# Attention: where the two empty places stand in the rotation of the work banks

**Profile.** The page is one execution under the profiler, slowest core; times in us unless marked ns, Lnnn a source line. Parts: engine busy times, 40 slices in busy tenths (PEclk is TensorE's granted clock), DMA queues, the critical chain, the costliest instruction groups (busy, mean ns, idle before and its releaser), DMA issues. The chain is left out here.

```text
span 2259.4 us, 65085 instructions
## 1 busy us (share of the span) xinstructions
PE 2070.6 (92%) x28676; PEld 1738.4 (77%) x28676; DVE 1453.5 (64%) x2619; ACT 1249.6 (55%) x1680; POOL 747.9 (33%) x571
## 2 busy tenths in 40 slices
PE   7999999999999999999999999688699998599993
PEld 5899999988888999999999998543133337599993
DVE  6555665555565565565565563536788874788885
ACT  3455555545555555555555555168799981366661
POOL 3232322222222222222222220000899962255551
PEclk9899999999999999999999999899899998699997
DMA  3111111111111111111111110214875530766663
GB/s 117 38 43 49 41 43 49 41 42 42 45 43 37 49 41 43 49 41 43 49 41 43 49 34 8 66 56 157 233 177 141 144 85 30 232 219 217 226 234 126
DMA packets 131138, 195.41 MB, mean 86 GB/s; under 512 B 18116, under 2 KB 109252, under 8 KB 130696
## 3 DMA queue, kind: packets, MB, share of 16 engines
q1 hardware_dynamic: 121832, 174.98, 25.8%
q0 software_dynamic: 4416, 12.06, 1.6%
q10 hardware_dynamic: 4608, 4.20, 0.6%
HBM read 159.61 MB, written 31.59 MB: 85 GB/s over the span
## 5 line engine op out<-in xcount | busy, mean ns | idle before, releaser
L560 DVE TENSOR_REDUCE max_part<-work 128x1 f32<-128x384 f32 (+1 forms) x1024 | 538.7, 570 | 304.0 <-PE work L692 278.5
L627 ACT ACTIVATE probs<-scores 128x1024 f32<-128x1024 f32 (+1 forms) x416 | 426.1, 1026 | 243.2 <-PE scores L717 222.2
L235 POOL TENSOR_TENSOR ctx_lo<-ctx_whole,ctx_hi 128x768 fp32r<-128x768 f32 (+1 forms) x128 | 232.2, 1815 | 787.4 <-DVE ctx_hi L229 787.4
L1343 POOL TENSOR_TENSOR decay<-steps_in,xn 128x1024 f32<-128x1024 f32 x126 | 243.7, 1964 | 132.9 <-POOLq L951 116.3
L555 DVE SCALAR_TENSOR_TENSOR keys_lo<-work,bk,keys_hi 128x384 fp32r<-128x384 f32 (+1 forms) x256 | 162.7, 635 | 156.4 <-ACT keys_hi L602 156.4
L602 ACT ACTIVATE keys_hi<-work,bk 128x384 fp32r<-128x384 f32 (+1 forms) x256 | 152.5, 596 | 180.2 <-PE work L672 180.2
L711 PE MATMUL scores<-q_hi,keys_hi 64*128 64x256 f32 (+1 forms) x1664 | 247.8, 288 | 2.9 <-issue 1.7
L711 PE MATMUL scores<-q_lo,keys_hi 64*128 64x256 f32 (+1 forms) x1664 | 239.6, 278 | 1.5 <-issue 1.5
L711 PE MATMUL scores<-q_hi,keys_lo 64*128 64x256 f32 (+1 forms) x1664 | 238.8, 278 | 0.0
L682 PE MATMUL work<-wv_hi,ctx_hi 128*128 128x256 f32 (+1 forms) x832 | 235.7, 283 | 1.9
L682 PE MATMUL work<-wv_hi,ctx_lo 128*128 128x256 f32 (+1 forms) x832 | 233.5, 281 | 0.0
(11 more groups left out here) (233 smaller groups left out, 4598.2 us busy)
## 6 DMA issues: line engine op xcount, KB each, us to landing
xs<-in_w_T SPq DMA_DIRECT2D x46, 1024.0 KB, 6.9
ctx_whole<-in_ctx_T SPq DMA_DIRECT2D x96, 384.0 KB, 3.2
steps_in<-scratch_results SPq DMA_DIRECT2D x256, 128.0 KB, 2.7
ctx_whole<-in_ctx_T SPq DMA_DIRECT2D x32, 449.0 KB, 3.8
scratch_results<-steps SPq DMA_DIRECT2D x16, 512.0 KB, 2.6
scratch_mixed<-mixed ACTq DMA_DIRECT2D x32, 128.0 KB, 1.7
scratch_z<-z SPq DMA_DIRECT2D x16, 256.0 KB, 3.7
zg<-scratch_z SPq DMA_DIRECT2D x16, 256.0 KB, 3.1
```

What stands on the lines that cost most here:

```text
L235: nc.gpsimd.tensor_tensor(s.ctx_lo[c][:, :, 0:n], s.ctx_whole[c % 2][:, :, 0:n], s.ctx_hi[c][:, :, 0:n].bitcast(F32), ALU.subtract).then_i ...
L560: nc.vector.reduce_max(max_part[par][:, place(pair), c:c + 1], bank[:, 0:CHUNKS[c][1]], AX) \
L627: nc.scalar.activation(probs[n % PROBS][0:rows, :], scores[slot][0:rows, :], ACT.Exp, scale=1.0 / HD ** 0.5).then_inc(exp_done, 1)
L1343: nc.gpsimd.tensor_tensor(decay[u % DS][:, :, 0:n], steps_in[t % LOADS][:, 0:1, 0:n].to_broadcast([P, 2, n]), a_rep[:, 2 * i:2 * i + 2, 0: ...
```

**Timings so far.**

| what | value |
|---|---|
| time, median of 3 | 2261.07 us (2260.78 to 2264.43) |
| the profiled execution: its time, its span | 2261.17 us, 2259.4 us |
| TensorE busy | 2070.6 us (92%) |
| VectorE busy | 1453.5 us (64%) |
| ScalarE busy | 1249.6 us (55%) |
| GpSimd busy | 747.9 us (33%) |
| from 700 to 1380 us: TensorE, VectorE, ScalarE busy | 667.28, 405.17, 363.26 us |

**Reference program.**

```python
Q = (layernorm(x) @ W_Q + b_Q)          # 16 heads of 16
K = (ctx @ W_K + b_K)                   # ctx: 32 batches of 1601 keys, width 256
V = (ctx @ W_V + b_V)
attn = softmax(Q @ K^T / sqrt(16))      # over the 1601 keys
x = x + (attn @ V) @ W_O + b_O
```

**Modification.** The list of units keeps its 49 real units, their order and its length of 51. The two empty places move from behind the values of tiles 11 and 12, where they stood in front of the row, into the run of values of tiles 2 to 7: one in front of tile 5 and one behind it. This changes which bank each unit behind them takes.

```diff
 PHASES = [
     ([0, 1, 2, 3], [maxima(0, 0, 2), maxima(0, 2, 4), maxima(0, 4, 6), maxima(0, 6, 8)],
-     maxima(1, 0, 2) + keys_unit(0, 2) + keys_unit(1, 2) + values_unit(2) + values_unit(3, 4) + values_unit(5)
-     + values_unit(6, 7)),
+     maxima(1, 0, 2) + keys_unit(0, 2) + keys_unit(1, 2) + values_unit(2) + values_unit(3, 4) + [None]
+     + values_unit(5) + [None] + values_unit(6, 7)),
     ([4, 5, 6, 7], [maxima(1, 2, 4), maxima(1, 4, 6), maxima(1, 6, 8), maxima(2, 0, 2)],
      maxima(2, 2, 4) + keys_unit(0, 3) + keys_unit(1, 3) + values_unit(8) + values_unit(9, 10)),
     ([8, 9, 10, 11, 12], [maxima(2, 4, 6), maxima(2, 6, 8), maxima(3, 0, 2), maxima(3, 2, 4), maxima(3, 4, 6)],
-     maxima(3, 6, 8) + values_unit(11, 12) + [None, None, ("row",)]),
+     maxima(3, 6, 8) + values_unit(11, 12) + [("row",)]),
 ]
```

**Effect.** Faster: a run takes 1.3% less time than it did.

| what | before | after |
|---|---|---|
| time, median of 4 runs each | 2260.93 us (2259.96 to 2264.43) | 2231.09 us (2230.32 to 2232.38) |
| ratio | | 0.9866, 95% interval 0.9849 to 0.9883 |
| span of the profiled execution | 2259.4 us | 2228.6 us |
| TensorE busy | 2070.6 us | 2063.5 us |
| last reduction of the maxima into their negative: start | 1391.15 us | 1361.96 us |

The change made the kernel 29.8 us faster; 2234 us was forecast. The same instructions run. The attention loop is where the time went: the negated maxima of the first batch are made at 67.4 and 67.5 us, those of the last 29.2 us earlier than before.

What follows compares the result with a forecast made beforehand. TensorE was taken to bound the attention loop. Removing the row's wait for the copy of the last values, 31 x 0.89 = 27.6 us with nothing added, gave 2233.5 us, predicted as 2234 us, range 2228 to 2245 us.

Steps and rivals of the forecast that it cites:

- the row waited for the copy and for nothing else: In front of the row of maxima: its weight load waits 30.6 us in 31 batches for the last values' copy.
- The forecast's one term: At the row of maxima: it could start at 714.77 instead of 715.66 us, 0.89 us a batch, 27.6 us in all.
- the copy of the last values now has slack in front of the second keys unit: Next batch's second keys unit: values copy done at 715.61 us, unit begins at 716.1 us, so 0.5 us of slack.
- the run of values has slack enough: Values of tiles 2 to 7: tile 2 copied by 732.8 us, tile 5's products at 733.6 us; 0.8 us slack, no wait.
- all other distances between fill and refill stay: In the bank rotation: apart from the places named, all other spacings were to stay; nothing added to the path.
- the regular gap that is left: In the attention loop: TensorE, busy 667 of 680 us, has its remaining regular gap before the row, 0.99 us a batch.
- The way to slower: At tile 2's copy: ScalarE late, TensorE waits over 1.1 us more a batch than it gains; 2267 us, chance 0.02 slower.

**Why the prediction was right.**

2234 us was forecast and 2231.09 us measured. The main cause is shown: in the kernel before, the row of maxima took the PSUM bank that the last values (tiles 11 and 12) had just left, and TensorE, which sets the pace of the attention loop, stood still until ScalarE had copied them: 30.6 us of waiting of the weight loads in 31 batches. With the two empty places elsewhere the row takes a bank that was read about 1 us before, the wait is gone, and a batch takes 41.27 instead of 42.27 us; 31 x 1.00 = 31.0 us by the evenly running batches, 29.8 us in the measured time (2260.93 to 2231.09 us). When the changed kernel was measured again the gain was 23.5 us at the same 41.28 us a batch; what moves the uneven batches and the parts around the loop stays open.

Point by point:

- That the row waited for the copy and for nothing else was right. Delaying the copy by 0.16 us lengthened a batch of the kernel before by 0.18 us (2266.8 instead of 2262.4 us), and a delay of 0.18 us did nothing to the changed kernel (41.28 us a batch). The row's other input, the negated maxima, ended 0.10 us before the last values product started, so it never held the row.
- The forecast's one term was 0.89 us a batch, 27.6 us in all, and it came out at 1.00 us. It took how much earlier the row could start. It left out that the keys unit behind the row also comes closer: it starts 0.14 us after the row in the changed kernel and 0.25 us after it in the kernel before. The idle time of the weight load, 0.99 us, was the better measure. Of the 31.0 us that this makes, 1.2 us do not show in the measured medians; that is less than the batches in the middle of the loop differ from run to run (4.6 us between two profiles of the changed kernel), and no finer account was made.
- That the copy of the last values now has slack in front of the second keys unit was right, but it was put at 0.5 us and is 0.26 us. Most of the difference is that the forecast went by the start of the products, and the weights of that unit load 0.17 us earlier (701.99 against 702.16 us). The slack was also measured, with a copy 0.85 us late: a batch took 0.56 us more, so it was 0.29 us by that. The error did no harm here, but the change had half the margin that was thought.
- That the run of values has slack enough was right, and by the number: tile 5 now takes the bank of tile 2, whose copy ends 0.84 us before tile 5's products start, 0.8 us forecast. The place matters, though. With both empty places in front of tile 5, which then takes the bank filled just before it, the kernel took 2261.9 us, the time of before: 26.4 us of new waits. With both behind tiles 6 and 7 it took 2235.0 us, 0.9874 of before, like the change itself. So the gain lies in taking the empty places away from the row, and the new places only had to be harmless.
- One unit farther the wait returns. With one empty place left in front of the row and the other behind tiles 6 and 7, the keys unit behind the row takes the values' bank: 20.8 us of waits there, and 2255.6 us, 6.5 us of the 30 gained. With both behind the row, the keys unit takes the row's own bank and waits 29.2 us for VectorE: 2265.2 us, no gain.
- The forecast said that all other distances between fill and refill stay. Read from the list of units, that is not so: the first keys unit of a batch now takes the bank of the last maximum, and tiles 6 and 7 that of a keys unit. No wait came of it: that maximum is read 0.56 us before the keys unit loads its weights, and the list of waits has no new wait for a bank.
- It called the gap in front of the row the regular gap that is left. It is the largest of three: 17.0 us in front of keys units and 10.8 us in front of the last values, put down to VectorE, stand in the kernel before and in the changed one alike. The change does not touch them, so the sum did not suffer.
- The way to slower was that ScalarE is late with the copy of tile 2. It did not occur: no wait for ScalarE's values shows in the changed kernel. Its working was loosely put: TensorE was to wait 1.1 us more than it gains, but the 2267 us given for it are 31 x 0.2 us over the kernel before, so 1.1 us of wait against 0.89 us of gain.

**What to carry to other kernels.**

In a strict rotation of buffers an empty place is not neutral: it shortens the distance between the fill and the refill of some buffer, so it belongs where that distance is longest in time, such as in front of work that uses no buffer of the ring, and away from a unit that follows its bank's former user within the time of the copy out. To judge such a move, list for each unit behind it which unit left its bank, and compare the end of that read with the unit's first weight load. On this kernel the waits estimated in this way came within 0.1 us or so for each place, and the one place left off the list (tiles 6 and 7 behind tiles 3 and 4) cost the 0.26 us a batch that moving one empty place away from the row would have gained. Where TensorE sets the pace, take the idle time of its weight loads as the size of a wait, not that of its products. A batch changed by 1.00 us with the wait at the row gone, by 1.06 us with both empty places behind the row, by 0.94 us with both in front of tile 5, and by 0.56 us with the copy 0.85 us late. The weight loads' idle time for these was 0.99, 0.97, 0.88 and 0.62 us a batch, that of the products 0.73, 0.78, 0.68 and 0.30 us.

**What the runs showed of the hardware that was not expected.**

A single product on 64 rows of the array between products on 128 rows costs far more than its length (the keys units' products, of the same 384 columns, follow each other at 0.18 us): moving one maxima product of each batch to such a place lengthened the batch by 0.51 us (2248.1 against 2238.7 us in time), and the weight loads on its two sides lie 0.69 us apart instead of 0.12 us. The same holds for the step from scores and maxima (64 rows) to keys or values (128 rows): a gap of 0.24 to 0.35 us stood there in every kernel. The profile mostly put it down to VectorE's maxima, 17.0 us in 60 times in front of keys units and 10.8 us in 31 times in front of the last values. The first of these is not VectorE's: the gap stayed at 0.31 us when the bank had been free for 0.45 us, and at 0.25 us when it had been free for 1.0 us. The second has the same form, but was not tried by itself. The Trainium skill, TensorEngine Tiling (Array Packing), section Key Properties, says that a change of the tiling mode, not of the tile alone, drains TensorE. The rows fit it, as the gap stays when the bank is free, though no row shows a drain by itself; here the gap was about 0.3 us a step.

A copy by ScalarE of 16 columns followed the one before it after about 0.06 us (16 of them from 1001.11 us, the next copy at 1002.13 us, so 1.02 / 16 us), and one of 64 columns after about 0.11 us (0.42 / 4 us), where one of 256 columns takes 0.27 us: cutting a copy into pieces of 64 delayed its end by only 0.16 to 0.18 us.
